# Graph attention layer on one core: skip bias by an adding transfer, equality mask on ScalarE, rearranged ends

**Profile.** The page is one execution under the profiler, slowest core; times in us unless marked ns, Lnnn a source line. Parts: engine busy times, 40 slices in busy tenths (PEclk is TensorE's granted clock), DMA queues, the critical chain, the costliest instruction groups (busy, mean ns, idle before and its releaser), DMA issues.

```text
span 886.6 us, 17675 instructions
## 1 busy us (share of the span) xinstructions
PE 843.5 (95%) x6415; PEld 797.7 (90%) x6415; DVE 792.4 (89%) x1839; ACT 542.5 (61%) x1166; POOL 603.1 (68%) x508
## 2 busy tenths in 40 slices
PE   1899999999999999999999999999999999999992
PEld 0789999999999999999999999999999999999981
DVE  4698889989999899899999998998999989989972
ACT  1556766666666666666666666666666666666610
POOL 5645547777777677676777777777767777777554
PEclk9999999999999999999999999999999999999997
DMA  6345555565666666666667667676677666666553
GB/s 205 119 154 196 194 163 182 171 208 186 182 200 191 184 193 184 206 191 184 204 198 185 191 191 207 188 198 199 193 188 193 203 188 193 212 187 191 137 96 46
DMA packets 74323, 161.34 MB, mean 182 GB/s; under 512 B 14057, under 2 KB 39772, under 8 KB 74236
## 3 DMA queue, kind: packets, MB, share of 16 engines
q1 hardware_dynamic: 44186, 109.74, 38.1%
q0 software_dynamic: 28352, 48.89, 24.0%
q10 hardware_dynamic: 1698, 1.58, 0.6%
HBM read 98.29 MB, written 64.30 MB: 183 GB/s over the span
## 4 chain that ended last, share of the span: by engine, by line
PE 88%; DVE 4%; DMA 2%; issue 2%; POOL 2%; ACT 1%; ACTq 0%; POOLq 0%; DVEq 0%
PE ps_y L1167 20%; PE ps_y L1172 10%; PE ps_kv L1182 10%; PE ps_hT L1155 10%; PE ps_y L1174 5%; PE ps_kv L1204 5%; PE ps_kv L1187 5%; PE ps_q L1182 5%; PE ps_hT_edge L1127 5%; PE ps_sums L1213 4%; PE ps_q L1187 3%; PE ps_kv L1207 2%; PE ps_e L1145 2%; DMA e_in<-in_edge_attr,tile_rows 2%; PE ps_q L1192 1%
## 5 line engine op out<-in xcount | busy, mean ns | idle before, releaser
L522 POOL DMA_INDIRECT x_edge<-in_x,tile_rows x196 | 206.5, 1054 | 178.7 <-PE ps_e L1145 125.5
L651 ACT ACTIVATE normed<-x_in,shift,rstd 128x256 f32<-128x256 f32 x391 | 221.6, 592 | 0.0
L1167 PE MATMUL ps_y<-w_qs_high,hT_high 128*128 128x256 f32 (+1 forms) x782 | 218.5, 302 | 0.0
L1167 PE MATMUL ps_y<-w_qs_low,hT_high 128*128 128x256 f32 (+1 forms) x782 | 202.4, 281 | 0.0
L536 POOL DMA_INDIRECT out_rows<-final,tile_rows x98 | 160.3, 1636 | 34.3 <-issue 20.7
L872 DVE TENSOR_TENSOR hT_low<-ps_hT,hT_high 128x512 fp32r<-128x512 f32 x196 | 133.7, 682 | 31.9 <-ACT hT_high L671 30.6
L1172 PE MATMUL ps_y<-w_qs_high,hT_low 128*128 128x256 f32 (+1 forms) x782 | 155.4, 280 | 0.0
L514 POOL TENSOR_TENSOR rstd<-var_eps,minus_half 128x6 f32<-128x6 f32 x98 | 132.9, 1357 | 29.5 <-DVE var_eps L894 24.5
L1167 PEld LDWEIGHTS ps_y<-w_qs_high,hT_high 128*128 128x128 f32 (+1 forms) x782 | 147.7, 189 | 0.0
L1167 PEld LDWEIGHTS ps_y<-w_qs_low,hT_high 128*128 128x128 f32 (+1 forms) x782 | 147.7, 189 | 0.0
L909 DVE TENSOR_TENSOR x_in<-ps_y,x_in 128x512 f32<-128x512 f32 x196 | 133.2, 679 | 15.4 <-PE ps_y L1174 15.1
(11 more groups left out here) (161 smaller groups left out, 1790.2 us busy)
## 6 DMA issues: line engine op xcount, KB each, us to landing
x_in<-in_x SPq DMA_DIRECT2D x97, 512.0 KB, 6.0
out_rows<-x_in SPq DMA_DIRECT2D x97, 512.0 KB, 3.1
dst_row<-dst_table SPq DMA_DIRECT2D x98, 64.0 KB, 5.0
x_edge<-in_x,tile_rows POOLq DMA_INDIRECT x196, 5.4
e_in<-in_edge_attr,tile_rows POOLq DMA_INDIRECT x98, 4.8
out_rows<-final,tile_rows POOLq DMA_INDIRECT x98
final<-dst_table SPq DMA_DIRECT2D x7, 56.0 KB
x_in<-in_x SPq DMA_DIRECT2D x1, 336.0 KB, 5.9
```

The lines of the kernel that those rows point to most:

```text
L522: pool.indirect_dma_start(out=to, out_offset=None, in_=table[:, :], in_offset=bass.IndirectOffsetOnAxis(ap=tile_rows[:, n, k:k + 1], axis= ...
L651: done = act.activation(normed[0:p, j, :], x_in[n % XR][0:p, j, :], ACT.Relu, scale=rstd[r][0:p, 2 + j:3 + j], bias=shift[r][0:p, 2 + j:3 ...
L1167: pe.matmul(at, hT[pair][:, k, c, 0:p], w_qs[part][:, c, D:2 * D], start=c == 0 and part == 0, stop=False)
```

**Old kernel.**

| | before |
|---|---|
| median of 3 runs, us | 889.0 |
| profiled execution, its own time, us | 888.36 |
| span of its profile, us | 886.6 |
| TensorE busy | 843.5 us (95%) |
| VectorE busy | 792.4 us (89%) |
| ScalarE busy | 542.5 us (61%) |
| GpSimd busy | 603.1 us (68%) |
| chain that ended last, share of TensorE | 88% |
| bytes moved, mean | 161.34 MB, 182 GB/s |
| queue of SyncE's transfers | 109.74 MB, 38.1% of the 16 engines' span |
| queue of GpSimd's transfers | 48.89 MB, 24.0% |

**Computes.**

```python
h = jnp.maximum(_layernorm(x), 0.0)
q = (h @ Wq + bq).reshape(n, H, C)
k = (h @ Wk + bk).reshape(n, H, C)
v = (h @ Wv + bv).reshape(n, H, C)
e = (edge_attr @ We).reshape(-1, H, C)
k_j = k[src] + e
v_j = v[src] + e
alpha = jnp.sum(q[dst] * k_j, axis=-1) / sqrt(C)
alpha = softmax of alpha over the edges of equal dst, per head
out = segment_sum(v_j * alpha[:, :, None], dst, n).reshape(n, HC)
out = out + h @ Ws + bs
return x + out
```

**Modification.** The skip bias `bs` is no longer a matmul of each 128-row product. It is kept on all partitions in `bs_all`, and once VectorE has added the products to the node rows, GpSimd issues a transfer that adds `bs_all` onto them in place; the store of group n-1 follows it, in step n. The mask `same` is made by ScalarE in two passes, the absolute difference of the destinations and then relu(1 - difference), instead of one comparison on VectorE. The breaks of a group of seven tiles are made by VectorE straight into `brk`, once per group, instead of all at once with a copy by ScalarE for each group. At the start, `low_of_hT(0)` comes ahead of the statistics of group 1, and the tables that are made inside the first steps come one step later. At the end, the last scatter is issued ahead of the wait for the earlier scatters.

```diff
--- before.py
+++ after.py
...
@@ -408,6 +413,7 @@
 
             def store_y(n):
                 u = n % 2
+                sp.wait_ge(s_y_bs[u], 16 * (n // 2 + 1))
                 if n == FULL:
                     sp.dma_start(out_rest, x_in[n % XR][0:RP, 0:RJ, :]).then_inc(s_store[u], 16)
                 else:
@@ -471,12 +477,12 @@
                     if n < XR - AHEAD:
                         sp.wait_ge(s_w_low, 3)
                     load_x(n + AHEAD)
-                for pair in range(2):
-                    sp.wait_ge(s_y[pair], n + 1)
-                store_y(n)
+                if n >= 1:
+                    store_y(n - 1)
 
             for n in range(TILES):
                 step(n)
+            store_y(TILES - 1)
             for m in range(WEIGHED, TILES):
                 next_row(m)
             sp.wait_ge(s_final, WEIGHED)
...
@@ -538,7 +544,18 @@
                     in_=final[:, m, :], in_offset=None,
                     bounds_check=N - 1, oob_is_err=False, compute_op=ALU.add).then_inc(s_scattered, 16)
 
+            def add_skip_bias(n):
+                p, tiles = nodes(n == FULL)
+                for pair in range(2):
+                    pool.wait_ge(s_y[pair], n + 1)
+                rows = x_in[n % XR][0:p, 0:tiles, :]
+                pool.dma_start(rows, bs_all[0:p, 0:tiles, :], accum_op=ALU.add).then_inc(s_y_bs[n % 2], 16)
+
             def step(n):
+                if n == 1:
+                    pool.wait_ge(s_bs, 16 * JT)
+                if n >= 1:
+                    add_skip_bias(n - 1)
                 if n + AHEAD < TILES:
                     gather(n + AHEAD)
                 if n + AHEAD - 1 < TILES:
@@ -571,6 +588,7 @@
                 rstd_of(n)
             for n in range(TILES):
                 step(n)
+            add_skip_bias(TILES - 1)
             for m in range(weighed_in(TILES - 2)[-1] + 1, SCATTERED):
                 assert m + BEHIND - STORED - REACH <= TILES - STORED
                 scatter(m, TILES - STORED)
@@ -578,12 +596,12 @@
                 scatter(m, TILES)
             pool.wait_ge(s_late, 1)
             some_late = pool.value_load(late[P - 1:P, 0:1], min_val=0, max_val=1)
-            pool.wait_ge(s_scattered, 16 * TILES)
             pool.wait_ge(s_fix, 2)
             pool.wait_ge(s_fixed, 1)
             pool.indirect_dma_start(
                 out=out[:, :], out_offset=bass.IndirectOffsetOnAxis(ap=fix_rows[:, 0:1], axis=0),
                 in_=fixed, in_offset=None, bounds_check=N - 1, oob_is_err=False, compute_op=ALU.add).then_inc(s_fix_out, 16)
+            pool.wait_ge(s_scattered, 16 * TILES)
             pool.wait_ge(s_fix_out, 16)
 
             with pool.If(some_late > 0):
...
@@ -617,6 +635,8 @@
                 act.dma_start(w, given.rearrange("(c p) d -> p c d", p=P)).then_inc(s_weights, 16)
             act.dma_start(bias_vk[:, :], bv[:].partition_broadcast(P)).then_inc(s_bias_all, 16)
             act.dma_start(bias_k_all, bk[:].partition_broadcast(P)).then_inc(s_bias_all, 16)
+            for j in range(JT):
+                act.dma_start(bs_all[:, j, :], bs[:].partition_broadcast(P)).then_inc(s_bs, 16)
 
 
 
@@ -624,8 +644,6 @@
                 act.wait_ge(s_alphaT, b + 1)
                 wait(act, s_share_T, b)
                 act.activation(alphaT[:, :], ps_alphaT, ACT.Copy).then_inc(s_alphaT_sb, 1)
-                act.wait_ge(s_break, 1)
-                act.activation(brk[:, :], breaks[:, b, :], ACT.Copy).then_inc(s_brk, 1)
 
             def exps(b):
                 act.wait_ge(s_below, b + 1)
@@ -671,6 +689,16 @@
                 act.activation(hT[pair][:, 0:count, :, 0:p],
                                ps_hT[:, :].rearrange("a (t c p) -> a t c p", t=2, c=KC)[:, 0:count, :, 0:p],
                                ACT.Copy).then_inc(s_hT[pair], 1)
+
+            def segments(m):
+
+                act.wait_ge(s_row[m % RR], 16 * (m // RR + 1))
+                wait(act, s_sums, m - 1)
+                act.activation(apart[m % 2][:, :], dst_row[m % RR][:, :], ACT.Abs, bias=less_dst[:, m:m + 1])\
+                    .then_inc(s_apart, 1)
+                act.wait_ge(s_apart, m + 1)
+                act.activation(same[m % 2][:, :], apart[m % 2][:, :], ACT.Relu, scale=-1.0, bias=1.0)\
+                    .then_inc(s_same, 1)
 
             def keys(n):
                 act.wait_ge(s_kv, n + 1)
@@ -689,6 +717,8 @@
                 if rows > 3:
                     normalise_node(n, 3)
                 keys(n)
+                for m in weighed_in(n):
+                    segments(m)
                 if b >= 0 and n % GT == 0:
                     turned_scores(b)
                 if b >= 0 and n % GT == 3:
@@ -717,6 +747,8 @@
             turned_scores(GROUPS - 1)
             exps(GROUPS - 1)
             shares(GROUPS - 1)
+            for m in range(WEIGHED, TILES):
+                segments(m)
             act.wait_ge(s_end_work, 6)
             act.activation(end_exp, end_exp, ACT.Exp, scale=SCALE).then_inc(s_end_exp, 1)
 
@@ -785,13 +817,11 @@
                 .then_inc(s_same_next, 1)
             def late_tables(n):
 
-                if n == 0:
+                if n == 1:
                     keys_of_tiles()
-                if n == 1:
-                    breaks_of_groups()
-                if n == 2:
+                if n == 3:
                     scatter_tables()
-                if n == 3:
+                if n == 4:
                     end_tables()
 
             def keys_of_tiles():
@@ -816,11 +846,13 @@
                 dve.tensor_scalar(fix_rows[:, :], fix_flags[:, 3:4], float(SKIP), None, ALU.add)\
                     .then_inc(s_fix, 1)
 
-            def breaks_of_groups():
-                dve.wait_ge(s_by_group, 16 * GT)
-                dve.wait_ge(s_const, 5)
-                dve.tensor_tensor(breaks[:, :, 1:P], by_group[:, :, 0:P - 1], by_group[:, :, 1:P],
-                                  ALU.subtract).then_inc(s_break, 1)
+            def breaks_of_group(b):
+
+                if b == 0:
+                    dve.wait_ge(s_by_group, 16 * GT)
+                    dve.wait_ge(s_const, 5)
+                dve.tensor_tensor(brk[:, 1:P], by_group[:, b, 0:P - 1], by_group[:, b, 1:P],
+                                  ALU.subtract).then_inc(s_brk, 1)
 
             def scatter_tables():
                 dve.wait_ge(s_spans_T, 1)
@@ -829,6 +861,7 @@
                 dve.scalar_tensor_tensor(out=scatter_rows[:, :], in0=dst_next[:, :], scalar=1 / APART,
                                          in1=span_skip[:, :], op0=ALU.mult, op1=ALU.add)\
                     .then_inc(s_same_next, 1)
+                dve.tensor_scalar(less_dst[:, :], dst_col[:, 1:TILES + 1], -1.0, None, ALU.mult).then_inc(s_less_dst, 1)
                 dve.wait_ge(s_limit, 2)
                 dve.scalar_tensor_tensor(out=over[:, :], in0=dst_col[:, 1:TILES + 1], scalar=1 / APART,
                                          in1=limit[:, :], op0=ALU.mult, op1=ALU.is_ge).then_inc(s_over, 1)
@@ -933,12 +966,6 @@
                 dve.tensor_reduce(out=alpha[n // GT % 2][:, at:at + H], in_=head_dim(qk[:, :]), op=ALU.add,
                                   axis=AX.X).then_inc(s_alpha, 1)
 
-            def segments(m):
-
-                dve.wait_ge(s_row[m % RR], 16 * (m // RR + 1))
-                dve.tensor_tensor(same[m % 2][:, :], dst_row[m % RR][:, :],
-                                  dst_col[:, m + 1:m + 2].to_broadcast([P, P]), ALU.is_equal).then_inc(s_same, 1)
-
             def weigh(m):
                 if m % GT == 0:
                     dve.wait_ge(s_att, m // GT + 1)
@@ -984,8 +1011,6 @@
             def step(n):
                 b = n // GT - 1
                 ahead = n + AHEAD - 1
-                for m in weighed_in(n):
-                    segments(m)
                 low_of_eT(n)
                 for m in weighed_in(n):
                     weigh(m)
@@ -998,6 +1023,8 @@
                 values(n)
                 low_of_node_hT(n, 1)
                 late_tables(n)
+                if n % GT == 4:
+                    breaks_of_group(n // GT)
                 if b >= 0 and n % GT == 0:
                     maxima(b)
                 if b >= 0 and n % GT == 1:
...
@@ -1029,9 +1056,9 @@
             edge_statistics(0)
             node_statistics(0)
             shifts(0)
+            low_of_hT(0)
             edge_statistics(1)
             node_statistics(1)
-            low_of_hT(0)
             shifts(1)
             dve.wait_ge(s_bias_all, 32)
             dve.tensor_tensor(bias_vk[:, :], bias_vk[:, :], bias_k_all, ALU.subtract).then_inc(s_bias_vk, 1)
...
@@ -1169,9 +1195,8 @@
                     if k == 0 and pair:
                         pe.wait_ge(s_hT_low_nodes[pair], n + 1)
                     for c in range(KC):
-                        pe.matmul(at, hT_low[pair][:, k, c, 0:p], w_qs[0][:, c, D:2 * D],
-                                  start=False, stop=False)
```

(29 more changed lines are left out.)

**Estimate beforehand.** The prediction took GpSimd to replace the matmul engine as the bound, leaving some 10 us of the 46 us freed; with about 4 us at the end, 889 - 10 - 4 = 875 us, range 847 to 914.

**Effect.** The kernel now needs 7.3% more time.

The changed kernel takes 954.6 us (median of four runs, 950.12 to 956.11) against 889.0 us before: a ratio of 1.073, 95% interval 1.071 to 1.075. It is 66 us slower, far outside the predicted range.

The account below looks back on a forecast made before the run.

Parts of the forecast that it names:

- Fewer matmuls free 0.47 us a step: Steady steps, TensorE: the four bias matmuls removed free about 0.47 us of 8.3 us a step, 46 us over 98 steps.
- An issue of the adding transfer costs GpSimd 0.6 us: GpSimd, each step: one direct adding transfer without an index list was estimated at 0.6 us, with 0.3 us pauses either side.
- GpSimd becomes the bound.: Steady steps: GpSimd's round grows from 7.03 to 8.2 us, so only about 0.1 us a step remains, some 10 us.
- The rival of 914 us: GpSimd: issue costs 1.0 us like a gather, about 29 us more, less 4 at the end; slower overall had 0.40.
- A round of 8.63 us: GpSimd's round in the slower case, with an issue of 1.0 us; 98 such steps were to give about 29 us more.
- If the issue were nearly free: Favourable case on GpSimd: the adding transfer's issue costs almost nothing, the matmul bound holds, and the time is about 848 us.
- The added bytes lengthen landings and eat the slack of the node ring: Transfer engines: another 512 KB a step lengthens landings and uses slack of the five-deep node-row ring; put into the upper range.
- The last fix-up scatter need not wait for the landing ahead of it: End of the kernel: the last fix-up no longer waits 3.64 us for the scatter ahead to land, worth 3 to 4 us.
- VectorE and ScalarE would keep up: Steady steps: VectorE, without the mask, would just keep up; ScalarE, busy 65.11 of 100 us, has room for two mask passes.

**Why the prediction was wrong, and what the time is made of.**

The main cause of the 66 us is a new loop of latencies. The adding transfer must wait for VectorE's last product addition of a step, and GpSimd, which works in order, has the three gathers of a later edge tile behind it. The gathers therefore start 1.24 us (issue 0.94, pause 0.30) after that wait instead of at once when TensorE has read the old rows, and their data reach VectorE late for the statistics of its next step. VectorE waited 93.9 us for gathered rows between 100 and 800 us, against 3.0 us in the kernel before. The late statistics delay the next product addition, which holds back the next gathers. With one more gather buffer and the gathers a step earlier, the same instructions and bytes took 896.8 us instead of 954.6, so 58 of the 66 us hang on how early the gathers are issued; with the skip bias left out but the bare wait kept ahead of the gathers, the kernel took 883.6 us, and 862.0 us without that wait.

Point by point:

- Fewer matmuls free 0.47 us a step, 46 us. The direction was right, the size too large: with neither matmul nor transfer the kernel took 862.0 us, 27 us less than before, and a step fell from 8.37 to 8.06 us. TensorE was still busy 395 of 400 us and VectorE 380, and the chain ran over TensorE for 50% and VectorE for 31% instead of 88% and 4%: VectorE had come up beside it. Which wait holds the other 19 us was not pursued.
- An issue of the adding transfer costs GpSimd 0.6 us. No row stood behind this figure; the issue measured 0.94 us in the median, near a gather's 1.00. GpSimd's round without a wait inside was 8.3 us all the same (for instance from 422.79 to 431.10): the adding transfer follows the scatter without a pause, where the sum had one of 0.3 us.
- "GpSimd becomes the bound." This is the step that failed. The prediction added up GpSimd's work and compared the sum with a step, 8.2 against 8.3 us, and never asked what the new issue waits for and what stands behind it. In the changed kernel a step takes 8.93 us, 0.6 more than the round, and GpSimd stood idle 62 us behind the product additions between 100 and 850 us. The rival of 914 us had the same fault: a dearer issue in the same sum. GpSimd did come near being the bound once the loop was gone: with the gathers issued ahead of the adding transfer its rounds took 8.3 to 8.8 us, a step 8.74, and its instructions had 34% of the chain, the pauses at issue another 26%.
- Two sums do not come out. A round of 8.63 us against the measured step of 8.37 gives about 25 us over 98 steps, and against the 8.3 of the text 32 us, not 29. If the issue were nearly free, 889 - 46 - 4 is 839 us, not 848. Neither would have brought 954.6 us into the range.
- The added bytes lengthen landings and eat the slack of the node ring. The landings did lengthen (edge rows 4.8 to 6.3 us, engines 0.68 to 0.92 busy), but bytes are not the cause of the loss: with 64 KB instead of 512 KB a step, and 0.66 busy, the kernel took 961.8 us. With all 512 KB, but the gathers issued ahead of the adding transfer, the edge rows landed in 4.3 us. The slack that ran out first was that of the gathers. The node ring comes next: with the gathers issued first it took 931.7 us, VectorE then waiting 60.9 us for node rows. With the gathers a step earlier the kernel stayed 35 us above 862.0 us, with load, adding transfer and store of the node rows at 38% of its chain and the transfer engines 0.98 busy; these two were not separated.
- The last fix-up scatter need not wait for the landing ahead of it, 3 to 4 us. With the matmul kept and the rest of the change in, the whole kernel was about 1 us faster (887.4 against 888.6 us); behind the last step its profile has 49.4 us, 50.9 before. In the changed kernel the gain was buried: a late row of destinations held the tail once for 4.43 us.
- VectorE and ScalarE would keep up. At the old pace they did: with the matmul kept and the mask in two ScalarE passes the kernel took 887.4 us, so the mask is neutral. At the faster pace of 8.06 us a step, with neither matmul nor transfer, VectorE had 31% of the chain, so it no longer kept up throughout.

Two effects added to the loop's latencies. The first is visible in one step of the chain of waits of the changed kernel (start us, us, what):

```profile
421.77 6.43 DMA e_in<-in_edge_attr,tile_rows
...
428.22 0.70 DVE bn L916
428.92 0.60 DVE hT_low L905
...
429.66 0.63 PE ps_hT L1181 x4
430.29 0.48 PE ps_y L1193 x4
430.76 0.24 PE ps_y L1198 x2
431.00 0.85 PE ps_y L1193 x4
431.85 0.43 PE ps_y L1198 x2
432.28 0.85 PE ps_hT_edge L1153 x4
433.13 0.85 PE ps_y L1193 x4
```

and in the stretches around it (length; busy of PE, PEld, DVE, ACT, POOL; clock; DMA share; GB/s):

```profile
428.00:430.00 2.00, 0.34 (x3) 0.37 (x4) 1.78 (x3) 0.76 (x3) 1.44 (x2) 1.00 1.14 248
430.00:432.00 2.00, 2.00 (x15) 2.00 (x14) 1.97 (x6) 1.57 (x3) 1.90 (x2) 0.72 1.07 191
432.00:434.00 2.00, 2.00 (x12) 2.00 (x10) 1.97 (x5) 0.60 (x1) 1.79 (x2) 0.50 0.77 256
```

TensorE was busy 0.34 of 2 us while it waited, and just afterwards its granted clock is 0.50, the level of 1.2 GHz: four `ps_y` matmuls take 0.85 us instead of 0.48, exactly when the late step should be caught up. The Trainium skill, "TensorE: Matmul & The Clock Gate", section "What's actually happening", says that activity releases the throttle and idleness brings it back; the two levels in these rows agree. Over the whole execution the effect is small: the mean granted clock was 0.983, against 0.994 before. The second effect, argued from timings and not tested by itself, is that landings of GpSimd's and SyncE's transfers lengthen each other when they are issued together: with the adding transfer cut to 64 KB, a gather issued within 0.4 us of a node load and a node store took 8.26 us to land.

An eighth of the bytes did not make an eighth of the time: the adding transfer landed after 3.4 us with 64 KB and after 5.9 us with 512 KB. The Trainium skill, "DMA: Bandwidth & Descriptors", section "Anatomy of one DMA", has a fixed part of about 2.0 us in each and adds the bytes at 436 GB/s, by which we estimate 2.2 and 3.2 us. A part that does not shrink with the bytes agrees with these landings; both took longer than the estimate, in a kernel with other transfers in flight, and the measured times decide. The Trainium skill, "DMA: Bandwidth & Descriptors", section "SWDGE vs HWDGE vs iDMA", ties adding during a transfer to GpSimd, so this transfer could not be handed to SyncE to get it out of the gathers' way; no run here tried that.

**What to carry to other kernels.**

Before work is put on an engine with time to spare, look at what the new instruction waits for and what stands behind it in that engine's order: a wait and an issue of 0.94 us a step, with the transfer, cost 93 us here (954.6 against 862.0), and 58 us of that came back when the prefetches queued behind them were issued a step earlier. A prefetch needs its distance in time, not only a free engine; count the loop (last producer, issue, landing, first use) against the steps it spans. If such a transfer is needed, deepen the prefetch first, and do not expect smaller transfers to mend a loop of latencies: with an eighth of the bytes the kernel still took 961.8 us.

**What the runs showed of the hardware.**

A direct adding transfer of 512 KB within on-chip memory, 128 rows of 4 KB, held GpSimd 0.94 us in the median (up to 1.47 when it started straight behind a scatter) and landed after 5.9 us; with 64 KB it held GpSimd the same 0.94 us. It raised the share of GpSimd's queue from 24.0% to 51.9%, about 280 us of all 16 engines for 51 MB, where SyncE's plain transfers took 323 us for 110 MB. If the gathers and scatters in that queue kept their share, the engines were busy nearly twice as long for a byte that is added as for a plain one; this is an estimate, as no run timed them apart. The granted clock fell to 0.50 after TensorE had waited 1.92 us in one step, and not after every such wait: from 409 to 411 us TensorE was busy 0.90 of 2 us, and the clock stayed at 1.00.
